# A graph-attention kernel's start: products of four tiles before the scores, part of the wa sums on ScalarE, and products on a zeroed tile

**Profiler page.** The page is one execution under the profiler, slowest core; times in us unless marked ns, Lnnn a source line. Parts: engine busy times, 40 slices in busy tenths (PEclk is TensorE's granted clock), DMA queues, the critical chain, the costliest instruction groups (busy, mean ns, idle before and its releaser), DMA issues. The chain is left out here.

```text
span 446.0 us, 13436 instructions; the slowest of 8 cores (439.2 to 446.0 us)
## 1 busy us (share of the span) xinstructions
PE 408.0 (91%) x5570; PEld 330.5 (74%) x5570; DVE 417.2 (94%) x718; ACT 348.4 (78%) x522; POOL 26.3 (6%) x33
## 2 busy tenths in 40 slices
PE   2989899999999999989999999999999999999920
PEld 0444344444444499989999999999999999999920
DVE  2989999999898999999999999999999999999993
ACT  4145444677677559999999999999999999999721
POOL 0000000000000000011011011011011001003000
PEclk9999999999999999999999999999999999999975
DMA  7958999979995262211272202202202202100012
GB/s 201 276 174 245 309 310 301 291 256 293 291 296 201 95 159 51 61 20 32 62 152 43 61 5 47 63 3 49 61 2 51 62 1 51 26 3 2 3 72 74
DMA packets 47825, 53.04 MB, mean 119 GB/s; under 512 B 32992, under 2 KB 33040, under 8 KB 47760
## 3 DMA queue, kind: packets, MB, share of 16 engines
q1 hardware_dynamic: 47760, 52.13, 41.1%
HBM read 44.14 MB, written 7.99 MB: 117 GB/s over the span
## 5 line engine op out<-in xcount | busy, mean ns | idle before, releaser
L440 ACT ACTIVATE sign<-s_b,s2p 128x768 int8<-128x768 f32 x294 | 249.9, 920 | 3.7 <-DVE pos L603 3.6
L965 PE MATMUL psum<-ring,pos 128*128 128x130 f16 x2304 | 162.9, 219 | 5.7 <-DVE neg L616 5.2
L965 PE MATMUL psum<-vn,neg 128*128 128x130 f16 x2304 | 161.8, 220 | 0.0
L931 PE MATMUL psum<-w_hl,ring 128*128 128x512 f16 x576 | 139.0, 395 | 9.0 <-DVE ring L533 8.8
L965 PEld LDWEIGHTS psum<-ring,pos 128*128 128x128 fp8e4 x2304 | 138.9, 97 | 8.4 <-issue 7.5
L965 PEld LDWEIGHTS psum<-vn,neg 128*128 128x128 fp8e4 x2304 | 138.2, 98 | 0.0
L931 PEld LDWEIGHTS psum<-w_hl,ring 128*128 128x128 f16 x576 | 54.8, 100 | 72.9 <-issue 16.1
L603 DVE SCALAR_TENSOR_TENSOR pos<-sign,near 128x768 uint32<-128x768 uint32 x96 | 91.1, 949 | 0.8 <-ACT sign L440 0.7
L402 ACT ACTIVATE ring<-vn 128x512 f16<-128x512 f32 x48 | 29.9, 626 | 35.6 <-PE psum L931 28.6
L584 DVE TENSOR_SCALAR sign<-s_b,s2p 128x768 uint8<-128x768 f32 x90 | 55.5, 616 | 0.0
L422 ACT ACTIVATE vn<-big 128x520 f16<-128x520 f32 x48 | 30.7, 640 | 19.7 <-DVE big L566 19.6
(11 more groups left out here) (80 smaller groups left out, 175.5 us busy)
## 6 DMA issues: line engine op xcount, KB each, us to landing
vn<-in_x_c SPq DMA_DIRECT2D x24, 512.0 KB, 6.9
work<-in_adj_t SPq DMA_DIRECT2D x20, 384.0 KB, 6.9
adj_more<-in_adj_t SPq DMA_DIRECT2D x18, 384.0 KB, 7.1
weighed_rows<-big SPq DMA_DIRECT2D x24, 260.0 KB, 6.1
big<-weighed_rows SPq DMA_DIRECT2D x24, 260.0 KB, 3.8
s_b<-in_adj_t SPq DMA_DIRECT2D x10, 384.0 KB, 7.4
s_b<-s_rows SPq DMA_DIRECT2D x8, 384.0 KB, 3.8
vn<-in_x_own SPq DMA_DIRECT2D x6, 256.0 KB, 5.9
```

The source lines that it names most:

```text
L440: last = nc.scalar.activation(sign[:, s % SIGNS, t, :], s1_b[:, h % 2, :], ACT.Sign, bias=s2p[:, 0, g * G + t, h:h + 1])
L931: last = nc.tensor.matmul(psum[:, h_bank(m), :], x_hl[:, m % XS, xh, k, :], w_hl[:, wh, k, :], start=k == 0 and n == 0, stop=k == KT - 1 a ...
L965: last = nc.tensor.matmul(acc_of(h, j, side), mask[:, s % RING, t, j * P:(j + 1) * P].bitcast(f8), values, start=first and j == rows[0], s ...
```

**Old kernel.**

| what | value |
|---|---|
| three runs | 442.94, 444.81, 444.60 us |
| the profiled execution | 447.75 us; its slowest core's span 446.0 us |
| spans of the 8 cores | 439.2 to 446.0 us |
| granted TensorE clock, mean by core | 0.968 to 0.978 |
| busy TensorE, VectorE, ScalarE | 408.0, 417.2, 348.4 us |

**Reference program.**

```python
h = einsum('ni,hif->hnf', x, W)                 # x 6144x512, W 8x512x64
s1 = einsum('hnf,hf->hn', h, a1); s2 = einsum('hnf,hf->hn', h, a2)
scores = leaky_relu(s1[:, :, None] + s2[:, None, :], negative_slope=0.2)
scores = where(adj > 0, scores, -9e15)          # adj 6144x6144
out = einsum('hnm,hmf->hnf', softmax(scores), h)
return layernorm(x + elu(concat_heads(out)))
```

**Patch.**

`H_FIRST` falls from 5 to 4: TensorE makes the products of tiles 0 to 3, their scores, then the score and the products of tile 4. `low_x(4)` moves from the middle of the wa sums to behind them. `wa_prod` has four buffers instead of two. Of the 64 sums, ScalarE takes 24 (16 of slice 0, 8 of slice 1), each an ACTIVATE over 64 elements with an accumulator output; VectorE keeps 40. GpSimd zeroes a tile first, and TensorE runs 16 matmuls of 512 columns on it, ahead of tile 0, into a PSUM bank that isn't otherwise used yet.

```diff
-    H_FIRST = XS
+    H_FIRST = XS - 1
+            blank = neg[:, 0].rearrange("p t n -> p (t n)").bitcast(f16)[:, 0:D]
-            w_at = x_at - KT * D - 6 * D
+            w_at = x_at - KT * D - 2 * D - KT * 2 * D
-            wa_prod = flat[:, w_at + KT * D + 2 * D:x_at].rearrange("p (s a c) -> p s a c", s=2, a=2)
+            wa_prod = flat[:, w_at + KT * D + 2 * D:x_at].rearrange("p (s a c) -> p s a c", s=KT, a=2)
+            ACT_WA = 2
+            WARM = 16
             @block.gpsimd
+                nc.gpsimd.memset(blank, 0.0).then_inc(blank_ready, 1)
             @block.scalar
                 for m in range(1, XS):
                     split_x(m)
-                act.wait_ge(wa_ready, KT)
+                for k in range(ACT_WA):
+                    act.wait_ge(wa_prod_done, k + 1)
+                    for a in range(2 - k):
+                        for h in range(H):
+                            nc.scalar.activation(wa_prod[:, k, a, h * F:(h + 1) * F], wa_prod[:, k, a, h * F:(h + 1) * F], ACT.Identity,
+                                                 accum_out=wa[:, k, a * H + h:a * H + h + 1]).then_inc(wa_ready_act, 1)
+                act.wait_ge(wa_ready_act, 3 * H)
+                act.wait_ge(wa_ready, KT - ACT_WA + 1)
                 nc.scalar.mul(wa_hl[:, :, 0:2 * H], wa[:], W_UP).then_inc(wa_high, 1)
             @block.vector
-                for k in range(KT + 1):
-                    if k < KT:
-                        if k >= 2:
-                            dve.wait_ge(wa_ready, k - 1)
-                        nc.vector.tensor_tensor(wa_prod[:, k % 2], w_in[:, k, :][:, None, :].broadcast_to([P, 2, D]), a_b[:],
-                                                ALU.mult).then_inc(wa_prod_done, 1)
-                    if k == 1:
-                        low_x(4)
-                    if k >= 1:
-                        dve.wait_ge(wa_prod_done, k)
-                        nc.vector.tensor_reduce(wa[:, k - 1, :], wa_prod[:, (k - 1) % 2].rearrange("p a (h f) -> p (a h) f", f=F),
+                for k in range(KT):
+                    nc.vector.tensor_tensor(wa_prod[:, k], w_in[:, k, :][:, None, :].broadcast_to([P, 2, D]), a_b[:],
+                                            ALU.mult).then_inc(wa_prod_done, 1)
+                    if k == ACT_WA:
+                        dve.wait_ge(wa_prod_done, ACT_WA)
+                        nc.vector.tensor_reduce(wa[:, 1, H:2 * H], wa_prod[:, 1, 1].rearrange("p (h f) -> p h f", f=F),
+                                                axis=AX.X, op=ALU.add).then_inc(wa_ready, 1)
+                    if k >= ACT_WA:
+                        dve.wait_ge(wa_prod_done, k + 1)
+                        nc.vector.tensor_reduce(wa[:, k, :], wa_prod[:, k].rearrange("p a (h f) -> p (a h) f", f=F),
                                                 axis=AX.X, op=ALU.add).then_inc(wa_ready, 1)
...
+                low_x(XS - 1)
                 for m in range(XS, MT):
             @block.tensor
-                    return H_FIRST if m < H_FIRST else min(m + 1 + min((m - H_FIRST) // LEAD_EVERY, S_LEAD), MT)
+                    return H_FIRST if m < H_FIRST else min(m + 1 + min(max(m - XS, 0) // LEAD_EVERY, S_LEAD), MT)
+                pe.wait_ge(blank_ready, 1)
+                for n in range(WARM):
+                    nc.tensor.matmul(psum[:, S1_BANK, :], blank[:, 0:P], blank, start=True, stop=True)
...
+                    if m == H_FIRST:
+                        pe.wait_ge(x_high, m + 1)
+                        pe.wait_ge(x_low, m + 1)
                     h_tile(m)
```

More of the change, by code:

```diff
@@ L188, in build @@
             wa_prod_done, wa_ready, wa_high, wa_low = sem("wa_prod_done"), sem("wa_ready"), sem("wa_high"), sem("wa_low")
+            wa_ready_act, blank_ready = sem("wa_ready_act"), sem("blank_ready")
             x_high, x_low = sem("x_high"), sem("x_low")
```

**Estimate beforehand.** The prediction took TensorE's stream to bound the kernel, with no idle time later: tile 5's products start near 26.4 us instead of 28.5, so 444.6 - 2.1 = 442.5 us; it predicted 442.6 us, between 440.4 and 445.2.

**After the run.** The kernel needs nearly the same time, 0.48% less.

The changed kernel takes 442.38 us in the median, the kernel before 444.5 us: ratio 0.9952, 95% interval 0.9936 to 0.9968, so faster by half a per cent. In some executions of most of these kernels some cores run at a lower mean granted clock (0.85 to 0.92) and take some 460 to 480 us: the ratios leave these executions out, as do all medians from here on (441.98 us then for the changed kernel, and the same 444.5 us for the kernel before), and "undisturbed cores" are all cores of all executions that kept their clock (above 0.97).

The account below looks back on a forecast made before the run.

Parts of the forecast that it names:

- wa is ready 2.4 us earlier: VectorE before the scores: 24 fewer sums (1.8 us) and one 0.68 us low half less, wa ready near 22.1 us.
- ScalarE's 24 sums take 5.0 us at 0.21 us each: ScalarE from about 16.3 us: each sum costs a short ACTIVATE, 0.21 us, 5.0 us in all, so VectorE still ends last.
- The feared 0.42 us: Slower case, 0.14: accumulator read-out doubles each ScalarE sum, 24 take 10 us, wa near 26.8 us, 447 us in all.
- The products on zeros run in idle time and buy little: TensorE at the start: 16 products bring four tiles' end from near 22 to about 20.5 us, but TensorE then waits for wa.
- Tile 4's 12 products take 0.26 us each, so tile 5's begin at 26.4 us, 2.1 us earlier: TensorE after the scores: tile 4's products, at the 0.81 clock's pace, end at 26.2 us and cover tile 5's split and read-out.
- What is gained at tile 5 reaches the end, no more: TensorE later has no idle time (80 to 110 us), so the 2.1 us gained at tile 5 should reach the end.

Follow-up runs that it names:

- second profile: The kernel before, unchanged, profiled once more on another chip: span 438.6 us on the core that kept its clock, 440.5 to 443.2 us on the others.
- the split alone: Kernel before with only 24 of 64 wa sums moved to ScalarE and four wa_prod buffers, old order, no products on zeros: 442.24 us against 443.70, ratio 0.9966.

**Why the prediction came out right, and which of its steps were wrong.**

Main cause of the outcome: with part of the wa sums (the sums that the scores wait for) on ScalarE, and with tile 4's products behind the first scores, TensorE no longer runs the products from tile 5 on at half clock. In the kernel before it waits for wa and then for tile 5's low half, and half clock follows. From tile 5's first product to the last of the stage the kernel before takes 123.1 us, the changed kernel 120.8 (medians of eight cores, the kernel before in a second profile, where no core shows the 0.81 clock); the one core there that kept its clock takes 121.5. These 2.3 us are the gain; tile 5 itself begins no earlier, at 27.4 us in both.

Without the 16 products on zeros the gain is larger: 440.05 us against 443.88, 3.8 us. The traces of that kernel and of the second profile, from two chips, give the same sum: tile 5's products begin at 25.7 us instead of 27.4, 1.7 us, and from there to the last product it takes 121.0 us instead of 123.1, 2.1 us, with no half clock left (0.50 from 28.5 to 35 us on the slowest core before, 1.00 after). So the products on zeros cost the changed kernel 1.7 us at the start of tile 5, and some 1.9 us of its time.

- **wa is ready 2.4 us earlier.** Right: on the profiled cores the reductions end at 21.32 us instead of 23.94. With all sums put back on VectorE, order and products on zeros kept, cores that kept their clock had a median span of 440.85 us against 438.7 for the changed kernel and 440.6 for the one before: all that the change had gained on them.
- **ScalarE's 24 sums take 5.0 us at 0.21 us each.** Nearly: 5.8 us, a pair of ACTIVATE and accumulator read every 0.24 us. The feared 0.42 us did not come, because the two overlap.
- **The products on zeros run in idle time and buy little.** Wrong, the first failed step. That TensorE would then wait for wa was foreseen, not that the wait costs clock. They end four tiles' products at 20.03 us, and as wa still comes at 22 us, TensorE stands idle for 2.00 us. Six of eight cores then drop to half clock. With these products left out the kernel took 440.05 us; with the gap filled by ten more of them 440.09 us, against 441.98 us for the changed kernel; and added alone to the kernel before they changed nothing (ratio 1.0).
- **Tile 4's 12 products take 0.26 us each, so tile 5's begin at 26.4 us, 2.1 us earlier.** Wrong, the mis-sized term. They took 0.37 us each, 4.44 us in all, and tile 5's products began at 27.51 us on the profiled core, 1.0 us earlier; in the median of the eight cores 0.8 us earlier than in the first profile of the kernel before, and not at all earlier than in its second. The 0.81 clock behind the 0.26 was of one execution: in the second profile no core shows it, and TensorE does not run to the scores without a break there but waits 1.36 us for wa.
- **What is gained at tile 5 reaches the end, no more.** Wrong as the account of the gain, since almost nothing was gained at tile 5. From there on the kernel before ran at half clock, behind its gaps of 1.36 and 1.57 us, and lost 1.7 to 3.4 us on seven of eight cores, part of it ahead of tile 5; the forecast counted those gaps as idle time and not as clock. The forecast was 2.1 us ahead of tile 5 and nothing behind it; measured were 0 us and 2.3 us against the second profile (0.8 and 2.9 us against the first, whose execution took 447.75 us). That 442.6 us met 442.38 us is luck: two wrong terms cancelled.
- **The order.** With the split alone the kernel took 442.24 us against 443.70, a gain of 1.5 us; with the order added, and still no products on zeros, 440.05 against 443.88, 3.8 us. So the order is worth the larger part, as tile 4's products cover the 1.57 us wait for tile 5's low half. That it pays only where wa comes early is likely, from the run with all sums on VectorE, but the order alone was not run.

The Trainium skill, "TensorE: Matmul & The Clock Gate", section "HAM oscillation — how this bites in real kernels", describes waits between groups of matmuls that put the array back to half clock. The traces agree: 0.50 from 28.5 to 35 us behind waits of 1.36 and 1.57 us in the kernel before, and 1.00 up to 160 us with the products on zeros left out, where one wait of at most 1.64 us remains ahead of the scores.

**What to carry to other kernels.**

An idle gap on TensorE can cost nearly as much again behind it in half clock (here 1.7 us behind 2.0), so look at the granted clock after a gap, not only at the gap. A warm-up ahead of a stage that waits for another engine can just move the idle time to a place where it hurts, as it did here: time the warm-up together with the next wait, or fill that wait too. Read the clock of all cores in more than one execution before a term of the sum rests on it. And when the time meets the forecast, look whether the gain sits where it was forecast.

**What the runs showed of the hardware.**

- An ACTIVATE over 64 elements with an accumulator output is two instructions, listed at 0.24 and 0.19 us, that overlap to one sum per 0.24 us; VectorE's reduction gives 16 such sums in 1.21 us, 0.08 us each.
- The kernel before lost its clock in two ways: to 0.81 for some 5 to 15 us at a time, on all cores of its first profile, and to 0.50, on four cores of that profile and behind the gaps on seven cores of its second. The Trainium skill, "TensorE: Matmul & The Clock Gate", section "Seeing it yourself", tells of a peak-current limit of 13/16 of the clock once three cores of a die run dense matmuls. The 0.81 agrees with that ratio, but eight cores ran dense matmuls at 1.00 from 80 to 110 us in the change without its warm-up; here the measurement decides.
- A gap didn't always cost clock: behind the gap ahead of the scores, core 4 of the changed kernel (3.3 us) kept full clock and core 6 (2.7 us) did not; one core of the kernel before kept it behind gaps of 1.24 and 1.58 us. What decides it between cores wasn't tried.
